# Causal attention with a feed-forward stage: diagonal score blocks packed into full PSUM banks

**Profiler page.** The page is one execution under the profiler, slowest core; times in us unless marked ns, Lnnn a source line. Parts: engine busy times, 40 slices in busy tenths (PEclk is TensorE's granted clock), DMA queues, the critical chain, the costliest instruction groups (busy, mean ns, idle before and its releaser), DMA issues. The chain is left out here.

```text
span 436.6 us, 8088 instructions
## 1 busy us (share of the span) xinstructions
PE 388.0 (89%) x2554; PEld 173.1 (40%) x2554; DVE 356.5 (82%) x791; ACT 329.8 (76%) x436; POOL 148.5 (34%) x180
## 2 busy tenths in 40 slices
PE   4997999999999999999998999978868899999980
PEld 2762332223322222332322333222326667777760
DVE  5897987889987889987889988899756897959533
ACT  2366999998999999899999898967545645555550
POOL 4177113235210144410153400046157641818230
PEclk9996999999999999999999999999888999999995
DMA  5167296954510121410112200000000000000000
GB/s 145 34 190 205 76 303 191 285 175 133 140 36 0 36 72 36 108 36 0 36 47 62 72 2 0 2 2 2 0 3 0 2 1 2 24 1 24 2 24 24
DMA packets 18822, 27.62 MB, mean 63 GB/s; under 512 B 4420, under 2 KB 10052, under 8 KB 18788
## 3 DMA queue, kind: packets, MB, share of 16 engines
q0 software_dynamic: 7472, 15.48, 13.3%
q1 hardware_dynamic: 11324, 11.81, 9.3%
HBM read 19.93 MB, written 7.34 MB: 62 GB/s over the span
## 5 line engine op out<-in xcount | busy, mean ns | idle before, releaser
L605 ACT ACTIVATE p_sb<-ps 128x1024 f32<-128x1024 f32 (+3 forms) x320 | 258.0, 924 | 27.0 <-PE ps L1020 26.2
L779 DVE TENSOR_SCALAR p_sb<-p_sb 128x1024 f32<-128x1024 f32 x192 | 135.9, 724 | 24.5 <-ACT p_sb L605 23.6
L1039 PE MATMUL ps<-p_sb,v_quad 128*9 128x512 f32 (+3 forms) x1280 | 150.5, 543 | 5.6 <-DVE p_sb L779 5.4
L1020 PE MATMUL ps<-q_st,k_st 48*128 48x512 f32 (+3 forms) x640 | 123.1, 437 | 12.1 <-ACT p_sb L605 10.1
L1020 PEld LDWEIGHTS ps<-q_st,k_st 48*128 48x128 f32 x640 | 53.9, 186 | 130.4 <-ACT p_sb L605 119.3
L456 POOL DMA_DIRECT2D k_st<-k_parts x64 | 41.4, 657 | 56.3 <-PE ps L1020 49.0
L783 DVE SCALAR_TENSOR_TENSOR p_sb<-p_sb,msk 128x256 f32<-128x256 f32 x128 | 55.4, 443 | 5.1 <-ACT p_sb L605 4.7
L442 POOL TENSOR_TENSOR rstd<-var_eps,neg_half 128x4 f32<-128x4 f32 x14 | 17.5, 1251 | 102.5 <-DVE var_eps L681 102.4
L660 ACT ACTIVATE gf<-ps,sc_sb 128x512 f32<-128x512 f32 x32 | 22.0, 688 | 36.1 <-PE ps L1115 36.1
L448 POOL DMA_DIRECT2D q_st<-q_parts x32 | 20.6, 673 | 70.4 <-PE ps L1020 56.5
L786 DVE TENSOR_SCALAR p_sb<-p_sb 128x768 f32<-128x768 f32 (+2 forms) x96 | 40.7, 424 | 0.0
(11 more groups left out here) (116 smaller groups left out, 387.0 us busy)
## 6 DMA issues: line engine op xcount, KB each, us to landing
k_st<-k_parts POOLq DMA_DIRECT2D x64, 96.0 KB, 2.6
q_st<-q_parts POOLq DMA_DIRECT2D x32, 192.0 KB, 3.6
q_parts<-part SPq DMA_DIRECT2D x32, 64.0 KB
k_parts<-part SPq DMA_DIRECT2D x32, 64.0 KB
w_hi<-in_h POOLq DMA_DIRECT2D x1, 2048.0 KB, 13.7
w_all<-in_h SPq DMA_DIRECT2D x1, 2048.0 KB, 16.6
x_sb<-in_x SPq DMA_DIRECT2D x4, 256.0 KB, 4.0
q_parts<-part SPq DMA_DIRECT2D x32, 32.0 KB
```

Of the source, the lines that this page charges most:

```text
L605: act.activation(p_sb[:, s % PBUF, 2 * half:2 * half + 2, c0:], ps[:, slot:slot + 2, c0:], ACT.Exp, scale=SCALE).then_inc(exp_done, 1)
L779: i = dve.tensor_scalar(p, p, LO, HI, ALU.max, ALU.min)
L1020: i = pe.matmul(ps[:, 2 * SLOT[h] + j, c0:], k_st[rows, kb // NB, key:key + 128], q_st[rows, t, half * TILE + c0:(half + 1) * TILE], start ...
L1039: i = pe.matmul(ps[32 * j:32 * j + VW, B_ACC + t % 2, c0:], v_quad[:, kb, j, :], p_sb[:, s % PBUF, 2 * (j % 2) + j // 2, c0:], start=(nth ...
```

**Old kernel.**

| | before |
|---|---|
| median of 3 runs | 440.43 us (437.99 to 440.75) |
| the profiled execution | 438.41 us, its span 436.6 us |
| PE busy | 388.0 us, 89% |
| DVE busy | 356.5 us, 82% |
| ACT busy | 329.8 us, 76% |
| POOL busy | 148.5 us, 34% |
| exp, ACT L605, 320 of them | 258.0 us busy, 27.0 us idle before them |
| clip, DVE L779, 192 full ones | 135.9 us busy |
| clip with mask, DVE L783, 128 | 55.4 us busy |
| clip beside the mask, DVE L786, 96 | 40.7 us busy |
| scores, PE L1020, 640 records | 123.1 us busy |
| weighing, PE L1039, 1280 records | 150.5 us busy |

**Task.**

```python
scores = jnp.einsum('bhqd,bhkd->bhqk', Q, K)
scores = jnp.clip(scores, -80.0, 80.0)
scores = jnp.where(causal, scores, -jnp.inf)
weights = jax.nn.softmax(scores / jnp.sqrt(jnp.float32(d_qk)), axis=-1)
attn = jnp.einsum('bhqk,bhkd->bhqd', weights, V)
...
x = x + _layernorm(attn_block(_layernorm(x)))
x = x + _layernorm(ffn_block(_layernorm(x)))
```

**Patch.** Block 0 of a diagonal keeps a step of its own ("wide"). Blocks 1 and 3, 384 and 128 columns, lie side by side in the banks of one step ("joined"). Block 2, 256 columns for each of four heads, fills a single pair of banks ("halved"), so that its step has one unit, not two. A tile has 3 diagonal steps with 5 units for 4 steps with 8 units, and a quad 36 steps with 68 units for 40 with 80; the diagonal steps are spread over the tile again, one after each third of its full steps. Every exp and the two parts of every clip now work on whole units. The matmuls keep their widths and number. The mask is loaded twice, side by side, so that one instruction masks both blocks of a joined unit. Counts of semaphores follow; the three pieces of work that were tied to steps 33, 35 and 37 of a quad are tied to 29, 31 and 33.

```diff
@@ -58,26 +58,44 @@

     out = []
     for t in range(NT):
-        blocks = []
-        for d in range(NB):
-            blocks += [NB * t + d] + [t * d + n for n in range(t)]
-        out += [(t, i, kb, max(0, kb - NB * t) * 128) for i, kb in enumerate(blocks)]
+        kinds = []
+        for d, kind in enumerate(("wide", "joined", "halved")):
+            kinds += [(kind, None)] + [("full", kb) for kb in range(NB * t * d // 3, NB * t * (d + 1) // 3)]
+        out += [(t, nth, kind, kb) for nth, (kind, kb) in enumerate(kinds)]
     return out
+
+
+def pieces(s):
+
+    t, _, kind, kb = STEPS[s]
+    d = NB * t
+    return {"full": [(kb, 0, 0)], "wide": [(d, 0, 0)], "joined": [(d + 1, 128, 128), (d + 3, 384, 0)], "halved": [(d + 2, 256, None)]}[kind]
+
+
+def place(kind, col, head):
+
+    a, hp = head // 2, head % 2
+    return (0, a, 256 * hp) if kind == "halved" else (hp, a, col)


 STEPS = steps()
 NSTEP = len(STEPS)

-KEYS_USED = [1 + max(s for s, (t, _, kb, _) in enumerate(STEPS) if t == NT - 1 and kb // NB == c) for c in range(NT)]
-LAST = [NB * (t + 1) * (t + 2) // 2 for t in range(NT)]
-EDGE = 7
+HALVES = [sum(1 if kind == "halved" else 2 for _, _, kind, _ in STEPS[:s]) for s in range(NSTEP + 1)]
+NHALF = HALVES[NSTEP]
+STEP_OF = [s for s in range(NSTEP) for _ in range(HALVES[s], HALVES[s + 1])]
+
+KEYS_USED = [1 + max(s for s, (t, *_) in enumerate(STEPS) if t == NT - 1 and any(kb // NB == c for kb, _, _ in pieces(s))) for c in range(NT)]
+NTH = [3 + NB * t for t in range(NT)]
+LAST = [sum(NTH[:t + 1]) for t in range(NT)]
+EDGE = 6
 EVACUATE, TURN, NORMALISE = 1, 3, 3
 LAG = 2

-SLOT = [h % SLOTS for h in range(2 * NSTEP)]
-SLOT_USED = [max(u for u in range(h - 2 * NSTEP, h) if SLOT[u % (2 * NSTEP)] == SLOT[h]) + 1 for h in range(2 * NSTEP)]
+SLOT = [h % SLOTS for h in range(NHALF)]
+SLOT_USED = [max(u for u in range(h - NHALF, h) if SLOT[u % (NHALF)] == SLOT[h]) + 1 for h in range(NHALF)]
 LO_MASK = 0xFFF
-LO_STEPS = (33, 35, 37)
+LO_STEPS = (29, 31, 33)
 LO_PIECES = len(LO_STEPS) * (NQ - 1)
 LO_COLS = -(-(3 + 2 * MB) * HID // (LO_PIECES * 128)) * 128
 LNB = 4
...
@@ -595,14 +614,13 @@

             def exps(q, s):

-                t, nth, kb, c0 = STEPS[s]
+                t, nth, kind, kb = STEPS[s]

                 wait(act, pv_done, q * NSTEP + (s - PBUF + 1))
-                for half in range(2):
-                    h = 2 * s + half
-                    act.wait_ge(scores_done, q * (2 * NSTEP) + (h + 1))
+                for half, h in enumerate(range(HALVES[s], HALVES[s + 1])):
+                    act.wait_ge(scores_done, q * (NHALF) + (h + 1))
                     slot = 2 * SLOT[h]
-                    act.activation(p_sb[:, s % PBUF, 2 * half:2 * half + 2, c0:], ps[:, slot:slot + 2, c0:],
+                    act.activation(p_sb[:, s % PBUF, 2 * half:2 * half + 2, :], ps[:, slot:slot + 2, :],
                                    ACT.Exp, scale=SCALE).then_inc(exp_done, 1)
             quads(act, exps, lambda: None)

...
@@ -766,24 +784,27 @@
...

             def clip(q, s, half):

-                t, nth, kb, c0 = STEPS[s]
-                dve.wait_ge(exp_done, q * (2 * NSTEP) + (2 * s + half + 1))
+                t, nth, kind, kb = STEPS[s]
+                dve.wait_ge(exp_done, q * NHALF + (HALVES[s] + half + 1))
                 p = p_sb[:, s % PBUF, 2 * half:2 * half + 2, :]
-                if kb < NB * t:
+                if kind == "full":
                     i = dve.tensor_scalar(p, p, LO, HI, ALU.max, ALU.min)
                 else:

-                    d = p[:, :, c0:c0 + 128]
-                    i = dve.scalar_tensor_tensor(d, d, LO, msk[:].unsqueeze(1).to_broadcast([128, 2, 128]), ALU.max, ALU.min)
-                    if c0 + 128 < TILE:
-                        r = p[:, :, c0 + 128:]
-                        i = dve.tensor_scalar(r, r, LO, HI, ALU.max, ALU.min)
+                    if kind == "halved":
+                        blocks = p.rearrange("p b (n c) -> p (b n) c", c=128)
+                        d, r, cover = blocks[:, 0:2 * NB:2, :], blocks[:, 1:2 * NB:2, :], msk[:, 0:128].unsqueeze(1).to_broadcast([128, NB, 128])
+                    else:
+                        n = {"wide": 128, "joined": 256}[kind]
+                        d, r, cover = p[:, :, 0:n], p[:, :, n:], msk[:, 0:n].unsqueeze(1).to_broadcast([128, 2, n])
+                    dve.scalar_tensor_tensor(d, d, LO, cover, ALU.max, ALU.min)
+                    i = dve.tensor_scalar(r, r, LO, HI, ALU.max, ALU.min)
                 i.then_inc(clip_done, 1)

             def evacuate(q, t):
...
@@ -862,8 +883,8 @@
 (3, 0): [(stats_att, 0)], (3, 4): [(copy_attnT, 1)], (3, 5): [(stats_ffn, 0)],(3, 6): [(take_y, 1)], (3, 7): [(stats_att, 1)], (3, 9): [(ffn_input, 0)], (3, 11): [(copy_attnT, 2)],(3, 13): [(take_y, 2)], (3, 14): [(stats_att, 2)]}

             def vector_step(q, s):
-                t, nth, kb, c0 = STEPS[s]
-                for half in range(2):
+                t, nth, _, _ = STEPS[s]
+                for half in range(HALVES[s + 1] - HALVES[s]):
                     clip(q, s, half)
                 if isinstance(q, int) and q == NQ - 1:
                     run(vector_extra, (t, nth))
...
@@ -1006,28 +1027,34 @@

             def scores(q, h):

-                s, half = h // 2, h % 2
-                t, nth, kb, c0 = STEPS[s]
+                s = STEP_OF[h]
+                half = h - HALVES[s]
+                t, nth, kind, _ = STEPS[s]
                 if nth == 0 and half == 0:
                     pe.wait_ge(q_in[t], (q + 1) * (16 * 2))
-                if kb == NB * t and half == 0:
+                if nth == 0 and half == 0:
                     pe.wait_ge(k_in[t], (q + 1) * (16 * 2 * PARTS))

-                wait(pe, exp_done, q * (2 * NSTEP) + SLOT_USED[h])
-                for j in range(2):
-                    rows = slice(HALF * j, HALF * j + ROWS)
-                    key = half * TILE + (kb % NB) * 128
-                    i = pe.matmul(ps[:, 2 * SLOT[h] + j, c0:], k_st[rows, kb // NB, key:key + 128],
-                                  q_st[rows, t, half * TILE + c0:(half + 1) * TILE], start=True, stop=True)
+                wait(pe, exp_done, q * (NHALF) + SLOT_USED[h])
+                for hp in range(2):
+                    for kb, c0, col in pieces(s):
+                        for a in range(2):
+                            unit, bank, first = place(kind, col, 2 * a + hp)
+                            if unit != half:
+                                continue
+                            rows = slice(HALF * a, HALF * a + ROWS)
+                            key = hp * TILE + (kb % NB) * 128
+                            i = pe.matmul(ps[:, 2 * SLOT[h] + bank, first:first + TILE - c0], k_st[rows, kb // NB, key:key + 128],
+                                          q_st[rows, t, hp * TILE + c0:(hp + 1) * TILE], start=True, stop=True)
                 i.then_inc(scores_done, 1)

             def weigh(q, s):

-                t, nth, kb, c0 = STEPS[s]
+                t, nth, kind, _ = STEPS[s]
                 if isinstance(q, int) and q == 0 and nth == 0 and t < 2:
                     pe.wait_ge(acc_zero, t + 1)
-                pe.wait_ge(clip_done, q * (2 * NSTEP) + (2 * s + 2))
-                if kb == NB * t:
+                pe.wait_ge(clip_done, q * (NHALF) + HALVES[s + 1])
+                if nth == 0:
                     pe.wait_ge(v_in, q * NT + (t + 1))
                 if nth == 0:

@@ -1035,9 +1062,11 @@
                     if isinstance(q, int) and q == NQ - 1 and t > 1:

                         pe.wait_ge(*{2: (flag_ready, 1), 3: (y_copied, 1)}[t])
-                for j in range(4):
-                    i = pe.matmul(ps[32 * j:32 * j + VW, B_ACC + t % 2, c0:], v_quad[:, kb, j, :], p_sb[:, s % PBUF, 2 * (j % 2) + j // 2, c0:],
-                                  start=(nth == 0), stop=(nth == NB * (t + 1) - 1))
+                for kb, c0, col in pieces(s):
+                    for head in range(4):
+                        unit, bank, first = place(kind, col, head)
+                        i = pe.matmul(ps[32 * head:32 * head + VW, B_ACC + t % 2, c0:], v_quad[:, kb, head, :],
+                                      p_sb[:, s % PBUF, 2 * unit + bank, first:first + TILE - c0], start=(nth == 0), stop=(nth == NTH[t] - 1))
                 i.then_inc(pv_done, 1)

             def turn(q, t):
...
@@ -1082,8 +1111,8 @@

             def tensor_step(q, s):
                 first = isinstance(q, int) and q == 0
-                scores(q, 2 * s)
-                scores(q, 2 * s + 1)
+                for h in range(HALVES[s], HALVES[s + 1]):
+                    scores(q, h)
                 if s >= LAG:
                     weigh(q, s - LAG)
                 elif not first:
```

More of the change, by code:

```diff
@@ L176, in build @@
         q_st = sb("q_st", [128, NT, 2 * TILE], F32R, stack=att)
-        msk = sb("msk", [128, 128], stack=att)
+        msk = sb("msk", [128, 256], stack=att)
```

(17 more changed lines are left out.)

**Predicted.** ScalarE was taken to bound the attention narrowly. Most of 2.2 us in each of three quads plus 1 us in the last gave 6 to 7.5 us: 440.4 - 6.9 = 433.5 us, range 428.5 to 438.5 us.

**Outcome.** Change in run time: -3.5%.

The packed kernel took 424.6 us (median of 4, 422.2 to 424.9) against 439.3 us in the same comparison: the ratio is 0.9646, with a 95% interval of 0.9608 to 0.9684. The forecast was 433.5 us, in a range of 428.5 to 438.5 us: the direction was right, the size was less than half of what came.

What follows compares the result with a forecast made beforehand.

Steps and rivals of the forecast that it cites:

- TensorE saves nothing, as its matmuls stay what they are: Attention matmuls on TensorE: they stay what they are, so the change was to save no time there.
- the 2.2 us a quad: ScalarE's saving from fewer exps: most of 2.2 us was expected in each of three quads.
- ScalarE is the limit, by a small margin: Attention, 205 to 275 us: ScalarE bounds it, busy 65.2 of 70 us; TensorE shows 67.0 us with waits inside.
- 0.54 us less: ScalarE's exps of one diagonal: 4.70 us for 5.24 us, over 16 tiles 8.6 us.
- half a microsecond a tile: VectorE's estimated saving in all from five masked clips for eight, though they become wider.
- at least 0.44 us: Price of each masked clip on VectorE, behind the estimate of its saving.
- That wait should stay: Quad's start, tile 0 all diagonal: ScalarE's 1.23 us wait for scores behind VectorE's work was to remain.
- I count 1 us there: Last quad: only 1 us saved, as faster exps lengthen waits such as 3.75 us for projection and norms.
- The way to a slower kernel: Single-unit steps: shorter lead starves exps, 0.7 us for each of 16, 443 us; slower by over 1%: chance 0.06.

**Why the prediction had the direction right and the size wrong.**

The packed kernel took 424.6 us for 439.3, 14.7 us less; 433.5 us was forecast, 6.9 us less, with 428.5 us as the lower bound.

**The main cause is the joining of blocks 1 and 3, the diagonal blocks of 384 and 128 columns, into one step, not the fewer exps on ScalarE.** With exps and clips both done block by block as before, so that ScalarE and VectorE had their old instructions back, the packed kernel took 427.8 us: 11.5 of the 14.7 us stayed. With only blocks 1 and 3 joined it took 424.0 us, the whole gain. With the diagonal blocks in the new order but nothing joined it took 441.1 us, where the kernel before took 439.8, slightly slower. The joined step at the old places was not run, so that what the new places add to it is open. The joining does two things: it shortens TensorE's sequence, and it removes the step in which ScalarE had almost nothing to do.

**The step that failed: "TensorE saves nothing, as its matmuls stay what they are."** No less work on TensorE was counted, and no less waiting of ScalarE for TensorE's scores: the 2.2 us a quad were ScalarE's own work alone. The matmuls do stay, but they come in fewer groups, and each group has a part that does not shrink with its width. The timeline of TensorE before shows it, the groups each with the one that follows (start, length, instruction x records):

```profile
171.61 0.62 PE L1020 MATMUL ps<-q_st,k_st 48*128 48x384 f32 x4
172.16 1.05 PE L1039 MATMUL ps<-p_sb,v_quad 128*9 128x512 f32 x8
...
174.55 0.44 PE L1020 MATMUL ps<-q_st,k_st 48*128 48x128 f32 x4
174.91 0.83 PE L1039 MATMUL ps<-p_sb,v_quad 128*9 128x384 f32 x8
...
198.44 0.83 PE L1039 MATMUL ps<-p_sb,v_quad 128*9 128x384 f32 x8
199.21 0.77 PE L1020 MATMUL ps<-q_st,k_st 48*128 48x256 f32 x4
...
207.87 0.41 PE L1039 MATMUL ps<-p_sb,v_quad 128*9 128x128 f32 x8
208.20 0.50 PE L1020 MATMUL ps<-q_st,k_st 48*128 48x512 f32 x2
```

and after, for the joined blocks:

```profile
191.94 1.05 PE L1068 MATMUL ps<-p_sb,v_quad 128*9 128x384 f32 x16
192.92 0.73 PE L1047 MATMUL ps<-q_st,k_st 48*128 48x512 f32 x4
...
210.52 0.79 PE L1047 MATMUL ps<-q_st,k_st 48*128 48x384 f32 x8
211.24 1.05 PE L1068 MATMUL ps<-p_sb,v_quad 128*9 128x512 f32 x8
```

A record's end is modelled and runs on past the start of the next group, so starts are compared. From the start of the scores to the start of what follows it is 0.55 + 0.36 = 0.91 us for 384 and 128 columns as two groups and 0.72 us as one. For the weighing it is 0.77 + 0.33 = 1.10 us for two groups and 0.98 us for one. That is 0.31 us a tile, 1.2 us a quad. The windows show TensorE 2.0 us less busy a quad with nothing changed but the steps; the rest of that is tails before gaps and waits inside groups. The Trainium skill says, in "TensorEngine Tiling (Array Packing)", section "Key Properties", that changing the tiling mode drains TensorE. The scores here use two groups of rows and the weighing four groups of columns, so each step changes over twice. The trace agrees that a group costs a fixed part, 0.19 us in the scores and 0.12 us in the weighing, and no run here separates a drain from other parts of it.

**The limit was named too narrowly.** "ScalarE is the limit, by a small margin" was read from 65.2 busy us of 70 us; TensorE's 67.0 us were put aside as holding waits. In truth the two take turns: in a full step ScalarE has more to do, 2 x 0.90 us for TensorE's 0.66 + 0.98 us, and in a narrow diagonal step TensorE has. A step of 128 columns gives ScalarE two exps in 0.66 us, while TensorE in that step weighs a full block, 1.05 us, and scores. Here is the view of all engines before, at such a step:

```profile
204.33 0.33 PE L1020 MATMUL ps<-q_st,k_st 48*128 48x128 f32 x2 [0.27 <-ACT p_sb L605]
204.59 0.12 PEld L1039 LDWEIGHTS ps<-p_sb,v_quad 128*9 128x9 f32 x8
204.59 1.05 PE L1039 MATMUL ps<-p_sb,v_quad 128*9 128x512 f32 x8
...
205.57 0.73 PE L1020 MATMUL ps<-q_st,k_st 48*128 48x512 f32 x4
...
206.11 2.85 ACT L605 ACTIVATE p_sb<-ps 128x1024 f32<-128x1024 f32 x3 [0.36 <-PE ps L1020]
```

ScalarE runs dry until the scores of 205.57 us arrive. When the kernel before left out 384 of the 512 columns of the full block's weighing in that step, in tiles 2 and 3, the waits of 0.36 and 0.64 us a quad went, and the kernel took 436.3 us (0.9936 of the kernel before); leaving out as much in the step of block 1 left the waits and took 439.2 us (0.9995). The joined step gives ScalarE 2 x 0.90 us of exps for 0.72 + 0.98 = 1.70 us of TensorE, and has no such hole. How the 1.9 us a quad that the steps alone brought divide between TensorE's fixed parts and this evening out was not separated by a run, but two bounds stand. TensorE's shorter sequence can give at most its 1.2 us. And when each of the two cuts above took 1.28 us a quad out of TensorE's sequence, the quad became only 0.57 and 0.38 us shorter. If the fixed parts pay as these cuts did, they are worth, as an estimate, 0.4 to 0.6 us a quad, and most of the 1.9 us is the evening out.

**The sum on ScalarE, "0.54 us less" a tile and 8.6 us in all, was over three times too large.** It priced an exp at busy time over count, 0.94, 0.79, 0.55 and 0.34 us for 1024, 768, 512 and 256 elements. That counts the tail of each record before a gap, some 0.12 us, and of the 32 exps of 256 elements half stood before one. Where the kernel before ran exps without a gap, the next one started 0.90, 0.69, 0.48 and 0.26 us later, though each waited for scores of its own. By these a diagonal goes from 2 x 2.33 = 4.66 to 5 x 0.90 = 4.50 us, 0.16 us less a tile and 2.6 us in all. The runs agree: with the exps put back block by block a quad was 0.37 us longer, and the kernel took 426.3 us for 424.6 with the clips packed, 427.8 for 426.5 with the clips split, 1.3 to 1.7 us in all. In the trace, 54 exps in 44.48 us stand for 48 in 44.11 us, 0.06 us for each one more. At the prices without gaps, ScalarE's exps fill 62.1 us of a quad of 67.40 us before and 61.5 of 64.66 us after: of the 2.74 us, 0.6 us is less work and the rest is less waiting.

**VectorE, "half a microsecond a tile":** with the clips block by block the kernel took 426.5 us for 424.6, and 427.8 for 426.3 with the exps split, so 1.5 to 1.9 us in all. VectorE was busy 59.32 us in a quad with its clips put back and 58.15 us with them packed, 0.3 us a tile and not 0.5, and only part of that reached the time. The "at least 0.44 us" of a masked clip was the mean of 34; single ones took 0.41 us. These differences and those of ScalarE are about as wide as the intervals of the ratios; the length of a quad in the traces (0.37 to 0.46 us more in each case, one traced execution of each) bears them out.

**"That wait should stay", of ScalarE's 1.23 us at a quad's start, was wrong.** ScalarE's 0.26 and 1.23 us there became 0.25 and 0.45 us with the packed kernel. With the clips split it was 0.90 us, with the exps split 0.50 us, with both split 0.95 us: most of what this wait lost was lost to VectorE's shorter clips.

**"I count 1 us there", for the last quad, was another mis-sized term.** It gave 5.1 us, from 81.9 to 76.8 us. The long wait of 3.75 us did stay (3.28 us), as forecast, but later ones, 1.74, 2.99 and 2.17 us, became 1.58, 0.89, and several of 0.3 to 0.8 us. With exps and clips both block by block 3.7 of the 5.1 us stayed. The last quad moved between 76.7 and 79.7 us among the four other packed kernels with no rule that their differences explain (it was 79.5 us with block 2 in two units, where the steady quads were the shortest); what sets it step by step stays open.

**The way to a slower kernel, that behind the single-unit step TensorE has a lead of only three units and waits for clips,** was real but small: with block 2 in two units a quad was 0.37 us shorter, 0.09 us a tile, not the 0.7 us that would have been needed to turn the result.

**What to carry to other kernels.**

Where one in-order engine alternates between two kinds of work a step, count groups as well as columns: a narrow step keeps its fixed parts on every engine. Above all it starves the engine that does little in it while another still handles the wide step of before. Price a saving on an engine that looks second in busy time too, and let its own rows for narrow and wide groups say whether "the same matmuls" cost the same. Busy time over count overprices an instruction that often stands before a gap; take its price from the distance between starts where there is no gap.

**What the runs showed of the hardware.**

Clips on VectorE took over twice as long beside large GpSimd operations. In the last quad's final tile the view of all engines after has, while GpSimd's tensor operations ran from 274.98 to 279.16 us,

```profile
274.98 1.05 POOL L521 TENSOR_TENSOR yb<-yb,mv 128x512 f32<-128x512 f32 x1
275.12 5.19 DVE L797 TENSOR_SCALAR p_sb<-p_sb 128x1024 f32<-128x1024 f32 x4
...
276.11 1.37 POOL L523 TENSOR_TENSOR yb<-yb,rstd 128x512 f32<-128x512 f32 x1
...
277.55 1.61 POOL L525 TENSOR_TENSOR x<-x_sb,yb 128x512 f32<-128x512 f32 x1
```

and before, in the same place,

```profile
284.94 5.17 DVE L779 TENSOR_SCALAR p_sb<-p_sb 128x1024 f32<-128x1024 f32 x4
```

Elsewhere four such clips in a row took 2.49 us and one alone 0.69 us. Of the four after, the three that overlap GpSimd's 128x512 operations took 1.45, 1.53 and 1.77 us, and the fourth, started at 279.63 us, 0.68 us. This is 2.7 us more of VectorE just ahead of ScalarE's waits of 3.75 us before and 3.28 us after, and TensorE's work ahead of the next scores waits for VectorE there; that it makes most of these waits is argued from the order of the records. It fits what the Trainium skill says in "SBUF — State Buffer", section "SBUF: two separate sides": VectorE and GpSimd share a pair of ports as an exclusive lock, held for a whole instruction, which VectorE wants when it runs in a 2-port mode, or, beside a GpSimd operation that reads SBUF, with two inputs in SBUF. No run here took GpSimd's work away to test it. And not every GpSimd operation does this: a clip at 273.92 us lay wholly within a 128x4 operation of GpSimd (1.40 us from 273.50 us) and took 0.68 us.

On ScalarE an exp that follows another without a gap costs about 0.05 us beyond its columns, whether it waits for a semaphore of its own (from start to start it is 0.90 us at 1024 elements and 0.26 us at 256, so 0.21 us for each 256 elements and 0.05 us beside) or not (0.06 us for each exp put back). On TensorE one group for two saved 0.19 us in the scores and 0.12 us in the weighing, at the same columns.
